# Adding the values' bias after the attention output is turned, on eight cores of one Trainium2 chip

## The chip, the cores and the metric

The kernel runs as one program on the 8 cores of one Trainium2 chip. Each core handles 512 of the 4 x 1024 tokens: core number divided by two gives the batch row, and the two cores of a row take alternate blocks of 128 tokens, so that the causal work is even. No core waits for another. The time is that of the slowest core, in device microseconds (us), and comparisons use the median of several executions. The engines of a core are TensorE (PE, with its weight loads PEld), VectorE (DVE), ScalarE (ACT), GpSimd (POOL) and SyncE (SP), which here issues all the transfers.

## What is computed

```
xn = layernorm(x)                                   # x: 4 x 1024 x 512
q, k, v = split(xn @ Wqkv + bqkv)                   # 16 heads of 32
attn = softmax(q k^T / sqrt(32) + ALiBi, causal)
s = concat_heads(attn @ v) @ Wo + bo
gate, up = split(xn @ dequant_fp4(gate_up))         # 2 x 1408
y = (silu(gate) * up) @ dequant_fp4(down)
out = x + s * silu(y / rms(y))
```

The rows of a softmax sum to one, so attn @ (v + bv) = attn @ v + bv, where bv is the last third of bqkv. The kernel keeps the values without their bias and adds bv to the attention output.

## The kernel before

**Number format.** Products run in float16 with every operand split into a rounded half ("hi") and the remainder ("lo"), three matmuls for one product. For what comes out of TensorE's transposes in the two PSUM banks `pt`, ScalarE rounds the hi half (`unit_to_hi`, L839) and VectorE then subtracts it to get the lo half (`unit_to_lo`, L1000). Each fill of a `pt` bank is a "unit"; units alternate between the two banks, and TensorE may fill a bank again only when the lo half of the unit two before is out (`unit_free`, L637, semaphore `unit_lo`).

**Main loop.** After a prologue (layernorm, the values, the first q and k, the first decoded weights) there are 64 attention steps, four a head: scores (L740), masked maximum on VectorE (L1062), exponent on ScalarE (L868), transposes of the probabilities (L647), their halves (L844, L1008), product with the values into `ops` (L760). Beside them TensorE runs the feed-forward's products (L655) in pieces that `fill_plan` deals out by their number of matmuls. All engines run lists that were written out ahead, in order, with semaphores between them.

**FP4 weights.** A batch of codes is decoded by VectorE in two halves (`decode`, L1011: L1031, L1032, L1036, L1039), the last operation of which is the shift L1044. GpSimd multiplies the identity by the scales (`lay_scales`, L534: L551), and TensorE multiplies codes by these diagonals into a `pt` bank (`turn_weights`, L665: L676). Every second one of these units is read in the same way as the others (L844, then L1008 with `wgu_sb` or `wqkv_sb` as its output); the rest go through a float32 copy (L881, L884, and the lo half on GpSimd at L532).

**GpSimd's other work.** Its list also holds the lo half of q and k (`qk_to_lo`, L521: L524), the lo half of the gated products (L574), powers for the norms (L578), and `head_out` (L557). Once a head, VectorE takes the reciprocal of the row sums and folds `ops` (L1070, L1071); GpSimd multiplies the two into `xo` (L562, 128 rows of 4 x 32), waits for its own result and adds the head's 32 values of bv, times V_SCALE (L566). After four heads TensorE turns 128 columns of `xo` (`turn_output`, L765, on `o_biased`), ScalarE rounds the hi half into `xoT` (`out_to_hi`, L846) and VectorE takes the lo half (`out_to_lo`, L1047, the row L1006). The last product (L774) with Wo follows the loop.

**bv's way in.** SP loads bv into `bv_sb` on all partitions (L465, 256 KB), behind the distances and ahead of the q and k weights of the later heads. GpSimd scales it (L600) between the last of its layernorm work and the first `lay_scales`.

Of the kernel before, what the change touches and what calls it, by code (L numbers as in the profile page):

```python
# [17 lines left out]
ALU = mybir.AluOpType  # L18
ACT = mybir.ActivationFunctionType
AX = mybir.AxisListType  # L20
F32 = mybir.dt.float32
# [4 lines left out]
P = 128  # L26
CORES = 8
HEADS, DH = 16, 32
HPG = P // DH
# [4 lines left out]
X_SCALE = 64.0  # L34
W_SCALE = 64.0
QK_SCALE = 16.0
V_SCALE = 64.0
# [8 lines left out]
def shape_constants(S, e):  # L46

    slopes = np.array(SLOPES, np.float32)

    a = np.arange(P)[:, None]  # L50
    col = np.arange(S)[None, :]
    pair, other, j = col // (2 * P), col // P % 2, col % P
    key = (2 * pair + np.where(other == 1, 1 - e, e)) * P + j
    query = (S // P - 2 + e) * P + a
    dist = np.where(key > query, -1e30, (key - query) * QK_SCALE * QK_SCALE).astype(np.float32)

    per_col = (1.0 / np.sqrt(DH)) / np.repeat(slopes.astype(np.float64), DH)
    qcol = (per_col.reshape(4, P).T * QK_SCALE).astype(np.float32)
    kcol = np.full((P, 4), QK_SCALE, np.float32)
    col = np.concatenate([qcol / (X_SCALE * W_SCALE), kcol / (X_SCALE * W_SCALE), qcol, kcol], axis=1)  # L60
    return {"dist": dist, "col": np.ascontiguousarray(col.astype(np.float32)),
            "ident": np.eye(P, dtype=np.float32)}

# [44 lines left out]
def gated_attention_ffn(nc, x, wqkv, colb_t, bv, wo, bo, gu_packed, gu_scales, dn_packed, dn_scales,  # L108
                        dist_t, col_t, ident_t, out):
    S, D = x.shape  # L110
    KT = D // P
    NT = S // P
    QT = NT // 2
    TQ = QT * P
# [87 lines left out]
    unit = {}  # L202
# [25 lines left out]
    with ExitStack() as ctx:  # L228
        def sb(name, shape, dt):
            return ctx.enter_context(nc.sbuf_tensor(name, shape, dt))  # L230

        def sem(name):
            return ctx.enter_context(nc.semaphore(name))
# [36 lines left out]
        dist = sb("dist", [P, S], F32)  # L270
        tf = sb("tf", [P, 2, 512], F32)
        th = sb("th", [P, 2, 512], F32)
        bv_sb = sb("bv_sb", [P, D], F32)

        code_region = sb("code_region", [P, GU_T * D // 8], U32)
        gu_in = code_region[:, :].rearrange("p (t w) -> p t w", t=GU_T)
# [5 lines left out]
        ored = sb("ored", [P, QT, DH], F32)  # L282
        ident = sb("ident", [P, P], F32)
        ident16 = sb("ident16", [P, P], F16)
        col = sb("col", [P, 16], F32)
        colb = sb("colb", [P, 8], F32)
        stats = sb("stats", [P, NT, 6], F32)
        mv = sb("mv", [P, NT, 2], F32)
# [13 lines left out]
        pt = [psum(f"pt{i}", 512) for i in range(2)]  # L302
# [50 lines left out]
        o_read = sem("o_read")  # L353
        rsum_done = sem("rsum_done")
        o_norm = sem("o_norm")
        o_biased = sem("o_biased")

        work_full = sem("work_full")
        v_hi = sem("v_hi")
# [77 lines left out]
        @block.sync  # L437
        def _(sp):
            def load_x(j):
                a, e = X_LOADS[j][0], X_LOADS[j][-1] + 1  # L440
                sp.dma_start(x_buf[:, a:e, :], x_t[:, a:e, :]).then_inc(x_in[j], 16)

            def load_w(piece):
                if piece == "v":
                    for k in range(KT):
                        sp.dma_start(wqkv_in[:, k, 2 * D:3 * D], wqkv[:, k, 2 * D:3 * D]).then_inc(wv_in[k], 16)
                else:
                    for c in (piece * P, D + piece * P):
                        sp.dma_start(wqkv_in[:, :, c:c + P], wqkv[:, :, c:c + P]).then_inc(w_in[piece], 16)

            load_x(0)
            load_x(1)
            sp.dma_start(ident[:, :], ident_t).then_inc(ident_in, 16)
            load_w("v")
            load_x(2)
            load_x(3)
            load_w(0)
            load_x(4)
            sp.dma_start(col[:, :], col_t).then_inc(small_in, 16)
            sp.dma_start(colb[:, :], colb_t).then_inc(small_in, 16)  # L460
            sp.dma_start(gu_in, gu_packed.bitcast(U32)).then_inc(gu_loaded, 16)
            sp.dma_start(scales_in[:, 0:GU_T * KT], gu_scales).then_inc(scales_loaded, 16)
            sp.dma_start(scales_in[:, GU_T * KT:], dn_scales).then_inc(scales_loaded, 16)
            sp.dma_start(dist[:, :], dist_t).then_inc(dist_in, 16)
            sp.dma_start(bv_sb[:, :], bv.partition_broadcast(P)).then_inc(bias_in, 16)  # L465
            for g in range(1, GROUPS):
                load_w(g)


            for h in range(HEADS):  # L470
                g, j = divmod(h, HPG)
                if h == DN_AT:
                    sp.wait_ge(codes, GU_BATCHES)
                    sp.dma_start(dn_in, dn_packed.bitcast(U32)).then_inc(dn_loaded, 16)
                    sp.dma_start(bo_sb, bo.partition_broadcast(P)).then_inc(bo_in, 16)
                if h == HEADS - 2:

                    sp.wait_ge(unit_full, unit["dec", DECS - 1] + 1)
                    sp.wait_ge(dec_lo, len(staged_no))
                    sp.dma_start(wo_in, wo).then_inc(wo_loaded, 16)  # L480
                if h >= 2:
                    sp.wait_ge(slot_full, QT * (h - 1))
                rows = slice(DH * j, DH * j + DH)
                places = [slice(DH * quarter, DH * quarter + DH) for quarter in range(4)]
                if j == 0:
                    sp.wait_ge(qk_hi, 3 * g + 2)
                    sp.wait_ge(qk_lo, 3 * g + 2)
                for quarter in range(4):
                    sp.dma_start(q4[places[quarter], h % 2, :], qk_nat[rows, g % 2, quarter // 2, 0:TQ]
                                 ).then_inc(q4_in[h % 2], 16)  # L490
                for quarter in (0, 2, 1, 3):
                    if j == 0 and quarter == 0:
                        sp.wait_ge(qk_hi, 3 * (g + 1))
                    if j == 0 and quarter == 1:
                        sp.wait_ge(qk_lo, 3 * (g + 1))
                    sp.dma_start(k4[places[quarter], h % 2, :], qk_nat[rows, g % 2, quarter % 2, TQ:TQ + S]
                                 ).then_inc(q4_in[h % 2], 16)

            sp.wait_ge(split_hi, SPLITS)
            sp.wait_ge(split_lo, SPLITS)  # L500
            x_own = x.rearrange("(n two p) d -> two p n d", two=2, p=P)[0]
            sp.dma_start(xres, x_own).then_inc(xres_in, 16)
            for n in range(QT):
                sp.wait_ge((res_even, res_odd)[n % 2], n // 2 + 1)
                sp.dma_start(out_t[:, n, :], xres[:, n, :]).then_inc(out_done, 16)
            sp.wait_ge(out_done, 16 * QT)

        @block.gpsimd
        def _(pool):
# [47 lines left out]
            def head_out(h):  # L557

                pool.wait_ge(rsum_done, h + 1)
                pool.wait_ge(o_read, h + 1)  # L560
                place = xo[:, :, h * DH:(h + 1) * DH]
                nc.gpsimd.tensor_tensor(place, ored[:, :, :], rsum[:, :].unsqueeze(2).broadcast_to([P, QT, DH]),  # L562
                                        ALU.mult).then_inc(o_norm, 1)
                pool.wait_ge(o_norm, h + 1)
                pool.wait_ge(bias_done, 1)
                nc.gpsimd.tensor_tensor(place, place, bv_sb[:, h * DH:(h + 1) * DH].unsqueeze(1).broadcast_to(  # L566
                    [P, QT, DH]), ALU.add).then_inc(o_biased, 1)

            def item(kind, i):
                if kind == "qk":  # L570
# [13 lines left out]
            def output_base(n):  # L584

                pool.wait_ge(gates_done, n + 1)
                if n == 0:
                    pool.wait_ge(xres_in, 16)
                    pool.wait_ge(bias_done, 2)
                nc.gpsimd.tensor_tensor(tf[:, n % 2, :], gates[:, n, :], bo_sb, ALU.mult).then_inc(bo_gated, 1)  # L590
                pool.wait_ge(bo_gated, n + 1)
                nc.gpsimd.tensor_tensor(xres[:, n, :], xres[:, n, :], tf[:, n % 2, :], ALU.add).then_inc(base_out, 1)
# [4 lines left out]
                if j >= 3:  # L597
                    normalise(tiles[1])
            pool.wait_ge(bias_in, 16)
            nc.gpsimd.tensor_scalar(bv_sb[:, :], bv_sb[:, :], V_SCALE, None, ALU.mult).then_inc(bias_done, 1)  # L600
            for q in range(4):
                lay_scales(0, q)
            qk_to_lo(0)
# [32 lines left out]
        def _(pe):  # L636
# [126 lines left out]
                    mm.then_inc(unit_used, 1)  # L763

            def turn_output(k):  # L765
                pe.wait_ge(o_biased, HPG * (k + 1))
                fill_transposes(unit["o", k], lambda n: xo[:, n, k * P:(k + 1) * P], QT)

            def project(n, blocks):
# [63 lines left out]
        def _(act):  # L833
# [5 lines left out]
            def unit_to_hi(u, dst, width, rows, scale=1.0):  # L839
                act.wait_ge(unit_full, u + 1)  # L840
                src = pt[u % 2][:, 0:width]
                if rows:
                    src = src.rearrange("p (k t) -> p k t", k=rows)
                nc.scalar.activation(dst, src, ACT.Copy, scale=scale).then_inc(unit_hi, 1)  # L844

            def out_to_hi(k):  # L846
                unit_to_hi(unit["o", k], xoT[:, 0, k, :], TQ, 0)

            def qk_out(i):
                buf, cols, t, g = qk_place(i)  # L850
# [124 lines left out]
        def _(dve):  # L975
# [69 lines left out]
                                            ALU.logical_shift_right).then_inc(codes, 1)  # L1045

            def out_to_lo(k):  # L1047
                unit_to_lo(unit["o", k], xoT[:, 1, k, :], xoT[:, 0, k, :], TQ, 0)

            def dec_to_lo(d):  # L1050
                if d not in staged_no:
# [209 lines left out]
```

## Time and profile before

| | us |
|---|---|
| median of 3 runs (261.33 to 261.48) | 261.47 |
| the profiled execution, whole | 260.92 |
| its span on the slowest core, first to last instruction | 259.1 |
| spans of the other cores | 257.5 to 259.1 |
| mean granted TensorE clock of that core | 0.986 |

The profiled execution is 0.55 us under the median, and 1.8 us of it lie outside the span. In the profile a row of the timeline gives start, duration, engine, line of the kernel, operation, output and inputs; the bracket is the time that the engine sat idle before the row and what ended that. The views that group instructions give durations as shortest, median and longest, in ns.

### The profile page before, as it was taken

To read this page: it belongs to the slowest core of one execution; us is meant where nothing else is said; L and a number is where in the kernel's file an instruction comes from. 1 tells how busy PE (TensorE), PEld (TensorE's weight loads), DVE (VectorE), ACT (ScalarE), POOL (GpSimd) and SP (SyncE) were. 2 spreads that over 40 slices of the span, in tenths; PEclk is the share of its full clock that TensorE was granted. 3 is DMA by queue.
4 is the path that set the end of the run, shared out by engine and by line. 5 is a ranking of instruction groups with operands and counts; after the bars stand their busy time and mean duration, and the time that the engine had idled before them with its cause. 6 is when DMAs were issued, how large, how long until landed. Compare 5 with 4: busy or idle time off the path is not lost.

```text
span 259.1 us, 5454 instructions; the slowest of 8 cores (257.5 to 259.1 us)
## 1 busy us (share of the span) xinstructions
PE 244.0 (94%) x1931; PEld 144.9 (56%) x1931; DVE 196.2 (76%) x430; ACT 175.1 (68%) x314; POOL 123.5 (48%) x141
## 2 busy tenths in 40 slices
PE   8498989999897999999999999999999999999993
PEld 3143544466564666656666666565666656666541
DVE  4558896677799998777878779897879668777244
ACT  3414457568978798866887887968686668678220
POOL 2013978806757366723145864656141140305782
PEclk9779999999999999999999999999999999999999
DMA  7899101220202020232011020202042110400004
GB/s 189 246 292 298 38 0 51 71 58 6 61 3 62 3 61 4 68 102 52 19 45 42 21 60 5 63 6 58 10 136 100 44 51 13 162 3 1 3 1 162
DMA packets 14763, 17.28 MB, mean 67 GB/s; under 512 B 3088, under 2 KB 9360, under 8 KB 14608
## 3 DMA queue, kind: packets, MB, share of 16 engines
q1 hardware_dynamic: 14736, 16.93, 22.7%
q8 instruction: 16, 0.26, 0.4%
q14 instruction: 11, 0.09, 0.1%
HBM read 9.58 MB, written 1.05 MB: 41 GB/s over the span
## 4 chain that ended last, share of the span: by engine, by line
PE 82%; ACT 5%; issue 4%; DVE 3%; DMA 3%; POOL 1%; SPq 1%; ACTq 0%; DVEq 0%; POOLq 0%
PE work L655 47%; PE pt L647 14%; PE ops L760 7%; PE longs L740 4%; PE pt L676 3%; DMA h_region<-in_wqkv 3%; PE work L693 2%; PE longs L774 2%; PE shorts L740 2%; ACT pt_sb L844 1%; PE work L774 1%; PE shorts L774 1%; POOL wgu_sb L532 1%; ACT wqkv_sb L837 1%; DVE pt_sb L1008 1%
## 5 line engine op out<-in xcount | busy, mean ns | idle before, releaser
L1008 DVE SCALAR_TENSOR_TENSOR pt_sb<-pt,pt_sb 128x512 f16<-128x512 f32 (+1 forms) x96 | 54.9, 598 | 26.9 <-ACT pt_sb L844 26.6
L655 PE MATMUL work<-xT,wgu_sb 128*128 128x512 f16 x264 | 64.5, 379 | 0.3 <-POOL wgu_sb L532 0.3
L844 ACT ACTIVATE pt_sb<-pt 128x512 f16<-128x512 f32 (+1 forms) x96 | 46.5, 517 | 13.5 <-PE pt L647 13.4
L868 ACT ACTIVATE scores_sb<-scores_sb,mn 128x256 f32<-128x256 f32 (+1 forms) x64 | 52.8, 825 | 2.5 <-DVE mn L1062 2.4
L647 PE MATMUL pt<-ident,scores_sb 128*128 128x128 f32 x320 | 46.1, 274 | 0.7 <-ACT x_region L881 0.4
L647 PEld LDWEIGHTS pt<-ident,scores_sb 128*128 128x128 f32 x320 | 37.3, 141 | 12.5 <-issue 3.3
L551 POOL TENSOR_TENSOR x_region<-ident,scales_in 128x512 f16<-128x512 f16 (+2 forms) x36 | 34.5, 969 | 20.4 <-DVE code_bits L1039 14.2
L655 PEld LDWEIGHTS work<-xT,wgu_sb 128*128 128x128 f16 x264 | 23.6, 98 | 21.7 <-issue 0.8
L655 PE MATMUL work<-xT,wqkv_sb 128*128 128x512 f16 x144 | 35.1, 379 | 0.6 <-issue 0.6
L1062 DVE CUSTOM_DVE_ANT_0 scores_sb<-longs,dist 128x1024 f32<-128x1024 f32 (+1 forms) x32 | 34.6, 1082 | 0.0
L655 PE MATMUL work<-wqkv_sb,h_region 128*128 128x512 f16 x132 | 31.4, 379 | 0.0
L760 PEld LDWEIGHTS ops<-vals,pt_sb 128*128 128x128 f16 x640 | 28.0, 97 | 4.5
L760 PE MATMUL ops<-vals,pt_sb 128*128 128x66 f16 x640 | 29.8, 193 | 0.0
L574 POOL TENSOR_TENSOR h_region<-th,h_region 128x512 f16<-128x512 f32 x11 | 12.7, 1158 | 34.5 <-ACT h_region L916 34.5
L655 PE MATMUL work<-wqkv_sb,xT 128*128 128x512 f16 x84 | 19.3, 380 | 1.1 <-DVE xT L1006 1.1
L655 PEld LDWEIGHTS work<-xT,wqkv_sb 128*128 128x128 f16 x144 | 13.1, 98 | 12.9 <-issue 0.8
L524 POOL TENSOR_TENSOR qk_nat<-tf,qk_nat 128x512 f16<-128x512 f32 x12 | 14.8, 1235 | 10.4 <-ACT qk_nat L863 10.4
L655 PEld LDWEIGHTS work<-wqkv_sb,h_region 128*128 128x128 f16 x132 | 12.0, 98 | 11.6
L1062 DVE CUSTOM_DVE_ANT_0 scores_sb<-shorts,dist 128x256 f32<-128x256 f32 (+1 forms) x32 | 17.6, 548 | 0.1
L740 PE MATMUL longs<-k,q 128*128 128x512 f16 x64 | 17.3, 353 | 0.0
L532 POOL TENSOR_TENSOR wgu_sb<-x_region,wgu_sb 128x512 f16<-128x512 f32 (+1 forms) x14 | 15.4, 1099 | 3.6 <-ACT wgu_sb L884 3.6
L562 POOL TENSOR_TENSOR xo<-ored,rsum 128x128 f32<-128x128 f32 x16 | 6.7, 420 | 20.0 <-DVE ored L1071 19.9
(86 smaller groups left out, 335.7 us busy)
## 6 DMA issues: line engine op xcount, KB each, us to landing
k<-qk_nat SPq DMA_DIRECT2D x64, 64.0 KB, 2.0
h_region<-in_wqkv SPq DMA_DIRECT2D x12, 256.0 KB, 7.1
q<-qk_nat SPq DMA_DIRECT2D x64, 32.0 KB, 1.9
x_region<-in_x SPq DMA_DIRECT2D x3, 512.0 KB, 9.5
x_region<-in_wo SPq DMA_DIRECT2D x1, 1024.0 KB, 5.5
x_region<-in_x SPq DMA_DIRECT2D x1, 1024.0 KB, 5.0
out<-x_region SPq DMA_DIRECT2D x4, 256.0 KB, 2.2
code_region<-in_gu_packed SPq DMA_DIRECT2D x1, 704.0 KB, 9.1
```

The costliest lines, as they stand in the source:

```text
L524: nc.gpsimd.tensor_tensor(qk_nat[:, buf, 1, cols], tf[:, i % 2, :], qk_nat[:, buf, 0, cols], ALU.subtract).then_inc(qk_lo, 1)
L532: nc.gpsimd.tensor_tensor(lo, staged[:, n % 2, 0:dec_width(d)], hi, ALU.subtract).then_inc(dec_lo, 1)
L551: nc.gpsimd.tensor_tensor(diag[k % 2][:, q * n * P:(q + 1) * n * P].rearrange("p (b e) -> p b e", b=n), ident16[:, :].unsqueeze(1).broadca ...
L574: nc.gpsimd.tensor_tensor(hT[i][:, 1, :], th[:, i % 2, :], hT[i][:, 0, :], ALU.subtract).then_inc(h_lo, 1)
L647: mm = nc.tensor.transpose(pt[u % 2][:, i * P:(i + 1) * P], source(i), ident[:, :])
L655: mm = nc.tensor.matmul(dst, *terms[i], start=(i == 0), stop=(i == n - 1))
L740: mm = nc.tensor.matmul(slots[s % 2][:, c:e], q4[:, h % 2, i * P:(i + 1) * P], k4[:, h % 2, c:e], start=True, stop=True)
L760: mm = nc.tensor.matmul(dst, pt_sb[:, place, c, b * P:(b + 1) * P], vals[:, t, h, :], start=(t == 0 and c == 0), stop=(t == 2 * i + 1 and ...
L844: nc.scalar.activation(dst, src, ACT.Copy, scale=scale).then_inc(unit_hi, 1)
L868: nc.scalar.activation(scores_of[n], scores_of[n], ACT.Exp, bias=mn[:, s % 4:s % 4 + 1], scale=-1.0).then_inc(exp_done, 1)
L1008: nc.vector.scalar_tensor_tensor(out=dst, in0=src, scalar=scale, in1=hi, op0=ALU.mult, op1=ALU.subtract).then_inc(unit_lo, 1)
L1062: nc.vector.tensor_tensor_reduce(scores_of[n], slots[s % 2][:, 0:WIDTH[n]], dist[:, S - WIDTH[n]:S], -SLOPES[s // QT] / QK_SCALE ** 2, 3e3 ...
```

## The change

The addition of bv moves from `xo`'s rows, where a feature is a column, to the turned output, where a feature is a partition and its bias one number per partition.

- SP loads bv as a column array `bvc`, 128 x 4, in 512 pieces of 4 bytes in place of 128 rows of 2 KB; `col` gets four more columns that hold V_SCALE.
- GpSimd scales it by one operation on 128 x 4 in place of one on 128 x 512, and signals `bv_done`. It now waits for `small_in` as well.
- `head_out` ends after the multiplication L562; the wait for its own result and the sixteen additions L566 are gone. TensorE's `turn_output` waits for `o_norm`.
- `out_to_hi` becomes Identity with `bvc` as a bias read from memory, and waits for `bv_done`. `out_to_lo` becomes (pt + bvc) - hi in one operation. Both run four times.

```diff
-        bv_sb = sb("bv_sb", [P, D], F32)
+        bvc = sb("bvc", [P, 4], F32)
...
-            sp.dma_start(bv_sb[:, :], bv.partition_broadcast(P)).then_inc(bias_in, 16)
+            with nc.allow_non_contiguous_dma("512 values, one per feature"):
+                sp.dma_start(bvc[:, :], bv.rearrange("(k p) -> p k", p=P)).then_inc(bias_in, 16)
...
                 nc.gpsimd.tensor_tensor(place, ored[:, :, :], rsum[:, :].unsqueeze(2).broadcast_to([P, QT, DH]),
                                         ALU.mult).then_inc(o_norm, 1)
-                pool.wait_ge(o_norm, h + 1)
-                pool.wait_ge(bias_done, 1)
-                nc.gpsimd.tensor_tensor(place, place, bv_sb[:, h * DH:(h + 1) * DH].unsqueeze(1).broadcast_to(
-                    [P, QT, DH]), ALU.add).then_inc(o_biased, 1)
...
             pool.wait_ge(bias_in, 16)
-            nc.gpsimd.tensor_scalar(bv_sb[:, :], bv_sb[:, :], V_SCALE, None, ALU.mult).then_inc(bias_done, 1)
+            pool.wait_ge(small_in, 32)
+            nc.gpsimd.tensor_tensor(bvc[:, :], bvc[:, :], col[:, 16:20], ALU.mult).then_inc(bv_done, 1)
...
-                pe.wait_ge(o_biased, HPG * (k + 1))
+                pe.wait_ge(o_norm, HPG * (k + 1))
...
-                unit_to_hi(unit["o", k], xoT[:, 0, k, :], TQ, 0)
+                u = unit["o", k]
+                act.wait_ge(bv_done, 1)
+                act.wait_ge(unit_full, u + 1)
+                nc.scalar.activation(xoT[:, 0, k, :], pt[u % 2][:, :], ACT.Identity,
+                                     bias=bvc[:, k:k + 1]).then_inc(unit_hi, 1)
...
-                unit_to_lo(unit["o", k], xoT[:, 1, k, :], xoT[:, 0, k, :], TQ, 0)
+                u = unit["o", k]
+                dve.wait_ge(unit_hi, split_no[u] + 1)
+                nc.vector.scalar_tensor_tensor(out=xoT[:, 1, k, :], in0=pt[u % 2][:, :], scalar=bvc[:, k:k + 1],
+                                               in1=xoT[:, 0, k, :], op0=ALU.add, op1=ALU.subtract).then_inc(unit_lo, 1)
```

GpSimd's list around the output of the seventh head (the lo half of decoded weights, L562, L566, the lo half of q or k, two diagonals), before:

```order
L532 TENSOR_TENSOR wgu_sb<-x_region,wgu_sb 128x256 [waits dec_hi]
L562 TENSOR_TENSOR xo<-ored,rsum 128x4x32 [waits o_read,rsum_done]
L566 TENSOR_TENSOR xo<-xo,bv_sb 128x4x32 [waits bias_done,o_norm]
L524 TENSOR_TENSOR qk_nat<-tf,qk_nat 128x512 [waits qk_hi]
L551 TENSOR_TENSOR x_region<-ident,scales_in 128x512 [waits codes] x2
L532 TENSOR_TENSOR wgu_sb<-x_region,wgu_sb 128x256 [waits dec_hi]
```

The same place in the changed kernel (its line numbers are 2 higher here):

```order
L534 TENSOR_TENSOR wgu_sb<-x_region,wgu_sb 128x256 [waits dec_hi]
L564 TENSOR_TENSOR xo<-ored,rsum 128x4x32 [waits o_read,rsum_done]
L526 TENSOR_TENSOR qk_nat<-tf,qk_nat 128x512 [waits qk_hi]
L553 TENSOR_TENSOR x_region<-ident,scales_in 128x512 [waits codes] x2
L534 TENSOR_TENSOR wgu_sb<-x_region,wgu_sb 128x256 [waits dec_hi]
```

The lo half of q and k stands directly behind the head's multiplication now. The lists of TensorE, VectorE, ScalarE and SP keep their rows and their order; only the shapes and operands named above differ.

## Rows read from the trace of the kernel before

**Rows 1.** The page's part on busy time by engine (us, share, instructions).

```profile
PE 244.0 (94%) x1931; PEld 144.9 (56%) x1931; DVE 196.2 (76%) x430; ACT 175.1 (68%) x314; POOL 123.5 (48%) x141
```

**Rows 2.** All instructions that touch bv_sb: ns shortest/median/longest, starts, forms.

```profile
L566 POOL TENSOR_TENSOR xo<-xo,bv_sb x16: 450/454/591, 70.9 to 243.5; 128x128 f32<-128x128 f32 x16
L465 SPq DMA_DIRECT2D bv_sb<-in_bv x1: 482/482/482, 15.0 to 15.0; - x1
L600 POOL TENSOR_SCALAR bv_sb<-bv_sb x1: 1812/1812/1812, 29.8 to 29.8; 128x512 f32<-128x512 f32 x1
```

**Rows 3.** The waits, whole span: engine, line, releaser: us, times, longest.

```profile
PE pt L676 <- DVE wgu_sb L1008: 2.1, 2, 1.6
...
PE work L655 <- POOL wgu_sb L532: 0.3, 1, 0.3
...
PEld pt L647 <- DVE pt_sb L1008: 0.2, 1, 0.2
```

**Rows 4.** The timeline of 142.3 to 145.4 us, around the seventh head's output.

```profile
142.46 0.62 ACT L863 CAST qk_nat<-tf 128x512 f16<-128x512 f32 x1
...
142.99 0.45 POOL L562 TENSOR_TENSOR xo<-ored,rsum 128x128 f32<-128x128 f32 x1
...
143.21 0.50 DVE L1039 SCALAR_TENSOR_TENSOR code_bits<-code_region,code_bits 128x256 uint32<-128x256 uint32 x1
...
143.51 0.52 POOL L566 TENSOR_TENSOR xo<-xo,bv_sb 128x128 f32<-128x128 f32 x1
143.75 0.57 DVE L1044 TENSOR_SCALAR code_bits<-code_bits 128x512 uint32<-128x512 uint32 x1
...
143.78 1.02 PE L655 MATMUL work<-xT,wqkv_sb 128*128 128x512 f16 x4
144.00 1.33 POOL L524 TENSOR_TENSOR qk_nat<-tf,qk_nat 128x512 f16<-128x512 f32 x1
...
144.24 0.41 DVE L1008 SCALAR_TENSOR_TENSOR wgu_sb<-pt,wgu_sb 128x256 f16<-128x256 f32 x1
...
144.80 0.27 PE L676 MATMUL pt<-x_region,code_bits 128*128 128x128 f16 x2
```

**Rows 5.** The timeline of 77.4 to 79.8 us, the longest wait of TensorE in the loop.

```profile
77.54 1.16 POOL L574 TENSOR_TENSOR h_region<-th,h_region 128x512 f16<-128x512 f32 x1 [2.06 <-ACT h_region L916]
77.56 1.42 DVE L1044 TENSOR_SCALAR code_bits<-code_bits 128x512 uint32<-128x512 uint32 x1
...
78.90 0.68 DVE L1008 SCALAR_TENSOR_TENSOR wgu_sb<-pt,wgu_sb 128x512 f16<-128x512 f32 x1
...
79.72 0.27 PE L676 MATMUL pt<-x_region,code_bits 128*128 128x128 f16 x2 [1.64 <-DVE wgu_sb L1008]
```

**Rows 6.** The timeline of 158 to 159.2 us, the shift L1044 with GpSimd idle.

```profile
158.55 0.43 DVE L1044 TENSOR_SCALAR code_bits<-code_bits 128x512 uint32<-128x512 uint32 x1
```

**Rows 7.** The timeline of 70.9 to 74.7 us, at the first head's addition.

```profile
71.22 0.56 DVE L1039 SCALAR_TENSOR_TENSOR code_bits<-raised,code_bits 128x256 uint32<-128x256 uint32 x1
...
74.01 0.87 ACT L844 ACTIVATE pt_sb<-pt 128x512 f16<-128x512 f32 x2
...
74.64 0.69 DVE L1008 SCALAR_TENSOR_TENSOR pt_sb<-pt,pt_sb 128x512 f16<-128x512 f32 x1
```

**Rows 8.** The timeline of 29.7 to 31.8 us, while GpSimd scales bv.

```profile
29.51 1.24 PE L655 MATMUL work<-xT,wqkv_sb 128*128 128x512 f16 x5
...
30.07 0.63 DVE L1155 CAST ident<-ident 128x128 f16<-128x128 f32 x1
...
30.88 0.78 ACT L856 ACTIVATE tf<-work,colb,col 128x512 f32<-128x512 f32 x1 [2.71 <-DVE colb L1157]
```

**Rows 9.** The timeline of 36.3 to 37.7 us, TensorE's first decoded weights.

```profile
37.51 0.38 PE L676 MATMUL pt<-x_region,code_bits 128*128 128x128 f16 x4 [0.70 <-issue]
```

**Rows 10.** ScalarE's timeline of 236.7 to 240.1 us, at the third turned output.

```profile
236.74 0.60 ACT L844 ACTIVATE xT<-pt 128x512 f16<-128x512 f32 x1 [0.60 <-PE pt L647]
237.23 0.68 ACT L920 ACTIVATE th<-work,rr 128x512 f32<-128x512 f32 x1
```

More of the change, by code:

```diff
@@ L59, in shape_constants @@
     kcol = np.full((P, 4), QK_SCALE, np.float32)
-    col = np.concatenate([qcol / (X_SCALE * W_SCALE), kcol / (X_SCALE * W_SCALE), qcol, kcol], axis=1)
+    col = np.concatenate([qcol / (X_SCALE * W_SCALE), kcol / (X_SCALE * W_SCALE), qcol, kcol,
+                          np.full((P, 4), V_SCALE, np.float32)], axis=1)
     return {"dist": dist, "col": np.ascontiguousarray(col.astype(np.float32)),
@@ L284, in gated_attention_ffn @@
         ident16 = sb("ident16", [P, P], F16)
-        col = sb("col", [P, 16], F32)
+        col = sb("col", [P, 20], F32)
         colb = sb("colb", [P, 8], F32)
@@ L355, in gated_attention_ffn @@
         o_norm = sem("o_norm")
-        o_biased = sem("o_biased")
+        bv_done = sem("bv_done")
         work_full = sem("work_full")
@@ L588, in output_base @@
                     pool.wait_ge(xres_in, 16)
-                    pool.wait_ge(bias_done, 2)
+                    pool.wait_ge(bias_done, 1)
                 nc.gpsimd.tensor_tensor(tf[:, n % 2, :], gates[:, n, :], bo_sb, ALU.mult).then_inc(bo_gated, 1)
```

## The prediction, written before the changed kernel ran

> **What bounds the kernel now.** I read the page's busy times first. TensorE is busy 244.0 of 259.1 us [rows 1], so the run is TensorE's list plus some 15 us in which it stands still, and most of those lie in the prologue and behind the last matmul. A relief of another engine is worth only what it takes out of a wait of TensorE; a hindrance costs only where it makes one. So the second view is that of the waits. In the loop TensorE waited for GpSimd once, 0.3 us, for the lo half of decoded weights, at the start. Its longest wait is for VectorE's row L1008, the lo half of decoded weights: twice, 2.1 us together [rows 3]. No wait of TensorE, ScalarE or VectorE names the addition L566. GpSimd is at 48% and has time to spare [rows 1]. What the addition leaves behind is therefore not a shorter path but another alignment of GpSimd's list with VectorE's, and the timeline has to say what that does.
>
> **How GpSimd and VectorE meet.** With GpSimd idle VectorE's shift L1044 takes 0.43 us [rows 6]. At 77.56 it took 1.42 us: GpSimd's L574 had started at 77.54 and ran to 78.70, and the shift ended at 78.98, 0.28 after it [rows 5]. At 143.75 it took 0.57: the addition L566 ended at 143.51 + 0.52 = 144.03, the shift at 144.32, 0.29 later [rows 4]. So a shift that meets a running GpSimd operation on SBUF ends 0.28 to 0.29 after that operation does. The other way round, L524 started at 144.00 while the shift was at work and ended at 145.33, 1.01 after the shift [rows 4]: who comes second stands until the first is through, and the queue goes by turns. The Trainium skill states the mechanism (SBUF — State Buffer, Who interferes with whom): VectorE's second SBUF port pair is GpSimd's too, an exclusive lock for whole instructions, and issue order decides who blocks. By that rule the trace agrees in both orders (1.42 against 0.43 us, and 1.33 for L524), and the rule speaks against removing a short operation when a long one moves into its place.
>
> **What the change does, part by part.** I sum against the profiled execution of 260.92 us.
>
> *The sixteen additions.* 16 x 0.454 us [rows 2] is 7.3 us of GpSimd, all beside TensorE's work; I cost the time itself at nothing. Of the sixteen places, one matters, the seventh head. Behind its addition stands L524, whose input has been ready since ScalarE's L863 ended at 142.46 + 0.62 = 143.08 [rows 4]. Without L566 it starts when L562 ends, 143.44. At that moment VectorE's L1039 (from 143.21) is waiting for L562 and comes first; it ends at 143.71 as before. Then L524 has its turn, and by the 1.01 above ends at 143.71 + 1.01 = 144.72. The shift L1044 starts at 143.75 as before, but now meets an operation of 1.2 us in place of the end of one of 0.5. It ends at 144.72 + 0.29 = 145.01 instead of 144.32: **0.69 us later**.
>
> Who waits for the shift? Next on VectorE is L1008 on `wgu_sb`, 144.24 + 0.41 = 144.65. TensorE's L676 at 144.80 needs that row, since it fills the bank that L1008 reads (`unit_free`). It starts 0.15 after L1008's end; at the wait the profile names as one for L1008, the distance is 79.72 - (78.90 + 0.68) = 0.14 [rows 5]. TensorE's matmuls before it were through feeding at 143.78 + 4 x 0.216 = 144.64 (0.216 us is the pace of a 512-column matmul: (1.24 - 0.38)/4 from the five at 29.51, the last of which lasts 0.38 [rows 8]). So L676 is already held for about 0.15 here, which the view of waits does not list, and there is no slack at all: VectorE's 0.69 passes to TensorE whole. Nothing behind gives it back. No later wait of TensorE is on an engine that runs ahead on its own; what VectorE, ScalarE and the transfers do next is released by TensorE and moves with it. Term: **+0.69**.
>
> *The other fifteen.* At the first head the addition also lengthened L1039, 0.56 where it would take 0.42 to 0.43, so VectorE is 0.13 ahead without it. That lead ends at 74.64, where L1008 starts 0.03 after ScalarE's half is out (74.01 + 0.60) [rows 7]. At the other places GpSimd's next row waits for someone else, or it meets none of VectorE's rows on two SBUF operands. 0.
>
> *GpSimd's scaling of bv*, 1.81 us at 29.83 [rows 2]. The cast L1155 beside it took 0.63 us for 128 columns, more than the shift needs for 512 [rows 6, 8]. With a tiny operation there, it is some 0.4 faster, and the biases of q and k (L1157, behind it) are ready before TensorE's product. ScalarE's L856 then starts just after the five matmuls end, 29.51 + 1.24 = 30.75, say at 30.79, not 30.88 [rows 8]. From there a chain of ScalarE, VectorE and GpSimd leads to TensorE's 0.70 wait at 37.51 [rows 9], so I take **-0.09**, bounds 0 and -0.13 (all of 30.88 - 30.75).
>
> *The load of bv.* Issued at 15.0, used at 29.8 [rows 2]: 14.8 us for either form to land in. The weights behind it in SP's queue are those of later heads. 0; only a load that took over 14.8 us would hold the first diagonals.
>
> *Reading the turned output.* The hi half goes from 0.60 to what a pointer costs: L920, with its scale in memory, takes 0.68 from PSUM, L856, with bias and scale, 0.78 [rows 8, 10]. I take 0.69, +0.09 each, bounds 0 and +0.18. By the Trainium skill's figure (ScalarE: Activation LUTs, What ACT_TABLE_LOAD costs), about 93 ns for each such operand, the term would be the same 0.09. VectorE's lo half was 0.69 as a subtraction and is a row of L1008's kind, 0.68 to 0.69 [rows 5, 7]: 0. Of four places one is on the path: at 236.74 ScalarE runs on without a gap [rows 10] to the probabilities whose lo half TensorE awaits (the wait of 0.2 us) [rows 3]. The others have some tenths of slack, the last over two us. Term: **+0.09**, bounds 0 and +0.18.
>
> **Sum:** 260.92 + 0.69 - 0.09 + 0.09 = 261.61; on the median of 261.47, which lies 0.55 above the profiled execution, **262.16, say 262.2 us**.
>
> **Rivals.**
>
> *Faster, or no slower: the meeting at 77.5 goes the other way* (261.2 us). There GpSimd came first by 0.02 [rows 5]. If VectorE comes 0.02 earlier, the shift takes 0.43 instead of 1.42 and TensorE's 1.64 shrinks by 1.0. For it: the 0.13 gained at 71.2 points that way. Against it: 74.64 cuts that lead to at most 0.03, and a start 0.03 behind a release looks like the bare handing over, so I think nothing is left. It decides from 0.02 us on. With the 0.69 paid as well this is 262.16 - 1.0 = 261.2; without that, 260.5. Chance 0.15: 0.06 for 261.2, 0.09 for what lies at 260.5.
>
> *No change* (261.5): the change does what it says, but L524 falls where it harms nothing, or TensorE's L676 was not held by L1008, and the relief of an engine at 48% buys nothing. For it: no view of waits lists L676 at 144.8. Against it: the 0.15 above. Chance 0.16.
>
> *GpSimd keeps the turn* (262.5): L524 follows L562 without letting L1039 in; then L1039 ends at 143.44 + 1.16 + 0.28 = 144.88 and the shift 0.43 later, 145.3, a delay of 1.0. Against it: in rows 4 L1039 did get its turn, 0.28 after L562's end. Chance 0.07, with anything that the load or the new waits might add.
>
> **How the numbers follow.** The forecast has 0.62. Its own range is 262.0 to 262.4 with the bounds above and some 0.1 of measurement. The range is 261.2 to 262.7: it takes in no change and the third rival, and leaves out the kinds of faster below 261.2. About 0.2% (0.5 us) is what a measurement of this kernel tells from none. The forecast's 0.7 lies near that bound: I give 0.88 of it and all of the third rival to slower, 0.55 + 0.07 = 0.62; the no-change case, the rest of the forecast and the 261.2 of the first rival to same, 0.16 + 0.07 + 0.06 = 0.29; the 260.5 is faster, 0.09.
>
> **What would show it.** In the changed kernel's trace, near 143.4, L524 (there L526) directly behind the head's multiplication; the shift behind it at some 1.27 us, not 0.57; the lo half on `wgu_sb` 0.7 late; a wait of TensorE before its codes of some 0.85, where 0.15 was. The shift at 77.5 still 1.4 us. ScalarE's first L856 right behind TensorE; its halves of the turned output 0.69. GpSimd about 9 us less busy. Wrong would be: TensorE's rows after 145 no later than before; or a shift at 77.5 of 0.43.

## The result, and the profile after

| | before | changed |
|---|---|---|
| median of 4 runs | 261.48 us (261.33 to 261.9) | 262.74 us (262.34 to 262.93) |
| ratio of the changed kernel to the one before | | 1.0043, 95% interval 1.0027 to 1.0059 |
| profiled execution | 260.92 us | 262.34 us |
| its span, slowest core | 259.1 us | 260.6 us |

The change costs 1.26 us; the interval of the ratio, times 261.5, runs from 0.7 to 1.5. The forecast was 262.2, 0.7 more than before: the sign is right and the size too small. The measured median, 262.74, lies at the upper end of the range (262.7), 0.04 above it. Lines have moved by a few numbers in the changed kernel: the shift is L1047 there, the halves L843 and L1011, the codes' matmul L675, the transposes L646, the readings of the turned output L849 and L1053.

The page's busy times (us, share, instructions), changed kernel:

```profile
PE 243.6 (93%) x1931; PEld 144.8 (56%) x1931; DVE 196.9 (76%) x430; ACT 175.5 (67%) x314; POOL 114.5 (44%) x125
```

GpSimd is 9.0 us less busy than in [rows 1] and nobody gained from it. The waits of TensorE that concern the change (us, times, longest):

```profile
PE pt L675 <- DVE wgu_sb L1011: 2.8, 3, 1.6
...
PEld pt L646 <- DVE pt_sb L1011: 0.6, 1, 0.6
...
PE pt L646 <- DVE pt_sb L1011: 0.4, 1, 0.4
```

Against [rows 3] the lo half of decoded weights now stops TensorE three times, not two, and 0.7 us more; and the lo half of the probabilities stops it for 0.6 where 0.2 stood. These are two new losses, 0.7 and 0.4, in two places. Busy times by stretch say the same. Columns: start and end, length, busy us (x instructions) of PE, PEld, DVE, ACT and POOL, granted clock, DMA share, GB/s. Kernel before, the two stretches that hold the two places:

```profile
143.00:146.50 3.50, 3.50 (x37) 2.25 (x36) 3.43 (x8) 2.87 (x7) 3.42 (x6) 1.00 0.10 25
...
236.00:242.00 6.00, 6.00 (x65) 3.99 (x64) 3.45 (x7) 4.10 (x9) 5.14 (x6) 1.00 0.01 1
```

Changed kernel:

```profile
143.00:146.50 3.50, 2.82 (x31) 1.78 (x30) 3.43 (x8) 2.34 (x6) 3.13 (x5) 1.00 0.11 28
146.50:236.00 89.50, 89.08 (x789) 56.78 (x788) 70.94 (x163) 67.79 (x124) 29.28 (x35) 1.00 0.18 51
236.00:242.00 6.00, 5.59 (x58) 3.74 (x56) 3.63 (x7) 4.85 (x11) 4.25 (x5) 1.00 0.01 1
```

TensorE loses 0.68 in the first stretch and 0.41 in the last, and in the 89.5 us between them its busy time is 89.08 in both kernels. The granted clock is full in all of them.

**The seventh head.** Timeline of the changed kernel, to be read beside [rows 4] (this core runs 0.28 us later by its own start):

```profile
143.27 0.45 POOL L564 TENSOR_TENSOR xo<-ored,rsum 128x128 f32<-128x128 f32 x1
...
143.49 0.50 DVE L1042 SCALAR_TENSOR_TENSOR code_bits<-code_region,code_bits 128x256 uint32<-128x256 uint32 x1
...
143.68 1.33 POOL L526 TENSOR_TENSOR qk_nat<-tf,qk_nat 128x512 f16<-128x512 f32 x1
144.03 1.26 DVE L1047 TENSOR_SCALAR code_bits<-code_bits 128x512 uint32<-128x512 uint32 x1
...
144.07 1.02 PE L654 MATMUL work<-xT,wqkv_sb 128*128 128x512 f16 x4
...
145.22 0.41 DVE L1011 SCALAR_TENSOR_TENSOR wgu_sb<-pt,wgu_sb 128x256 f16<-128x256 f32 x1
...
145.77 0.27 PE L675 MATMUL pt<-x_region,code_bits 128*128 128x128 f16 x2 [0.68 <-DVE wgu_sb L1011]
```

The lo half of q or k stands where the addition stood. VectorE's row got its turn in between, the GpSimd operation ended at 145.01, the shift 0.28 after it at 145.29. TensorE's four matmuls were fed at 144.07 + 4 x 0.216 = 144.93, and its codes start at 145.77, 0.84 later, where 0.15 was before.

**The third turned output.** Kernel before, the rows that follow [rows 10]:

```profile
237.80 0.94 ACT L868 ACTIVATE scores_sb<-scores_sb,mn 128x768 f32<-128x768 f32 x1
...
238.62 0.60 ACT L844 ACTIVATE pt_sb<-pt 128x512 f16<-128x512 f32 x1
...
240.00 0.20 PEld L647 LDWEIGHTS pt<-ident,scores_sb 128*128 128x128 f32 x2 [0.21 <-DVE pt_sb L1008]
```

Changed kernel, first turned output (two rows), then the third:

```profile
225.30 0.63 PE L646 MATMUL pt<-ident,xo 128*128 128x128 f32 x4
...
226.03 0.69 ACT L849 ACTIVATE xT<-pt,bvc 128x512 f16<-128x512 f32 x1 [0.66 <-PE pt L646]
...
238.05 0.69 ACT L849 ACTIVATE xT<-pt,bvc 128x512 f16<-128x512 f32 x1 [0.94 <-PE pt L646]
...
238.63 0.68 ACT L923 ACTIVATE th<-work,rr 128x512 f32<-128x512 f32 x1
238.77 0.75 DVE L1053 SCALAR_TENSOR_TENSOR xT<-pt,bvc,xT 128x512 f16<-128x512 f32 x1 [1.35 <-ACT xT L849]
239.20 0.93 ACT L871 ACTIVATE scores_sb<-scores_sb,mn 128x768 f32<-128x768 f32 x1
...
240.03 0.60 ACT L843 ACTIVATE pt_sb<-pt 128x512 f16<-128x512 f32 x1
...
241.40 0.20 PEld L646 LDWEIGHTS pt<-ident,scores_sb 128*128 128x128 f32 x2 [0.64 <-DVE pt_sb L1011]
```

The operation takes 0.69, as forecast. But ScalarE idles 0.94 us ahead of it, where before, and at the first output, it idles 0.60 and 0.66. So the reading costs not only its pointer but also its start, and the wait of the weight load grows from 0.21 to 0.64.

**All cores.** The records of the trace have ns. I took three kinds of number from them on every core: TensorE's *hold* at a place (the distance of two matmuls' starts less the pace, 216 ns behind a 512-column one, 110 behind a transpose), the *loop* (from the first codes matmul to the last matmul of all), and the start of each reading of turned output behind its last transpose. Cores agree within some 20 ns in the holds and 0.1 us in the loop:

| us | before | changed | difference |
|---|---|---|---|
| hold ahead of the first codes (37.5) | 0.866 | 0.781 | -0.085 |
| hold at 78 | 1.80 | 1.80 | 0 |
| hold at 98 | 0.63 | 0.63 | 0 |
| hold at 144 | 0.150 | 0.855 | +0.705 |
| hold at 240 | 0.135 | 0.565 | +0.430 |
| loop | 217.22 | 218.34 | +1.12 |
| starts of the four readings | 0.309 x4 | 0.370, 0.370, 0.649, 0.370 | |

The sum is 0.705 + 0.430 - 0.085 = 1.05 us of the 1.26. The other 0.2 us is in none of these places; 1.05 lies inside the interval.

On the chip that ran e1 to e4 below, the loop of cores 4 to 7 was 1.1 to 1.8 us longer than that of cores 0 to 3, so their rows are of cores 0 to 3 and their totals bear less.

### The profile page after: what moved, and what is told of

Its sections match the earlier page's. It is cut to its first block, busy times and chain, and to the rows that moved or that the text cites. A ratio compares the mean times of both kernels' runs of the same rounds, so it can differ in the third digit from the quotient of the medians.

```text
span 260.6 us, 5427 instructions; the slowest of 8 cores (259.1 to 260.6 us)
## 1 busy us (share of the span) xinstructions
PE 243.6 (93%) x1931; PEld 144.8 (56%) x1931; DVE 196.9 (76%) x430; ACT 175.5 (67%) x314; POOL 114.5 (44%) x125
## 3 DMA queue, kind: packets, MB, share of 16 engines
HBM read 9.32 MB, written 1.05 MB: 40 GB/s over the span
## 4 chain that ended last, share of the span: by engine, by line
PE 78%; ACT 6%; DVE 5%; issue 4%; DMA 3%; POOL 2%; SPq 1%; ACTq 0%; DVEq 0%; POOLq 0%
PE work L654 44%; PE pt L646 13%; PE ops L759 6%; PE longs L739 4%; DMA h_region<-in_wqkv 3%; PE pt L675 3%; PE longs L773 2%; DVE pt_sb L1011 2%; PE work L692 2%; PE shorts L739 2%; ACT pt_sb L843 2%; PE work L773 1%; PE shorts L773 1%; POOL wgu_sb L534 1%; ACT wqkv_sb L836 1%
## 5 line engine op out<-in xcount | busy, mean ns | idle before, releaser
L1011 DVE SCALAR_TENSOR_TENSOR pt_sb<-pt,pt_sb 128x512 f16<-128x512 f32 (+1 forms) x96 | 54.8, 598 | 26.2 <-ACT pt_sb L843 25.8
L843 ACT ACTIVATE pt_sb<-pt 128x512 f16<-128x512 f32 (+1 forms) x96 | 46.7, 518 | 13.0 <-PE pt L646 12.9
L646 PE MATMUL pt<-ident,scores_sb 128*128 128x128 f32 x320 | 46.1, 274 | 1.1 <-DVE pt_sb L1011 0.4
L646 PEld LDWEIGHTS pt<-ident,scores_sb 128*128 128x128 f32 x320 | 37.3, 141 | 13.0 <-issue 3.3
L526 POOL TENSOR_TENSOR qk_nat<-tf,qk_nat 128x512 f16<-128x512 f32 x12 | 14.6, 1223 | 12.5 <-ACT qk_nat L866 12.5
L675 PE MATMUL pt<-x_region,code_bits 128*128 128x128 f16 x132 | 13.0, 218 | 3.8 <-DVE wgu_sb L1011 2.8
```

The lines of the kernel that those rows point to most:

```text
L526: nc.gpsimd.tensor_tensor(qk_nat[:, buf, 1, cols], tf[:, i % 2, :], qk_nat[:, buf, 0, cols], ALU.subtract).then_inc(qk_lo, 1)
L646: mm = nc.tensor.transpose(pt[u % 2][:, i * P:(i + 1) * P], source(i), ident[:, :])
L675: mm = nc.tensor.matmul(pt[u % 2][:, b * P:(b + 1) * P], codes_of, diag[k % 2][:, block * P:(block + 1) * P], start=True, stop=True)
L1011: nc.vector.scalar_tensor_tensor(out=dst, in0=src, scalar=scale, in1=hi, op0=ALU.mult, op1=ALU.subtract).then_inc(unit_lo, 1)
```

## The experiments

Each loss has more than one theory. At 144: the removal of the seventh addition alone (the forecast), or GpSimd's other list. At 240: the pointer, the second semaphore wait that the reading got, or the place of the reading in ScalarE's list. The ratios are to the kernel before as it ran beside each group: 262.93 for e1 to e4, 261.9 for e5 to e8, 261.68 for e9 and e10.

| | hold at 37.5 | at 144 | at 240 | loop | us | ratio to before |
|---|---|---|---|---|---|---|
| before | 0.87 | 0.15 | 0.135 | 217.22 | | |
| changed | 0.78 | 0.855 | 0.565 | 218.34 | 262.74 | 1.0043 |
| e1, dead seventh addition | 0.78 | 0.09 | 0.566 | 217.56 | 263.54 | 1.0019, 0.9997 to 1.0040 |
| e2, only the additions gone | 0.866 | 0.855 | 0.135 | 217.92 | 263.51 | 1.0019, 1.0004 to 1.0035 |
| e3, `bv_done` awaited once | 0.78 | 0.853 | 0.383 | 218.15 | 264.15 | 1.0041, 1.0018 to 1.0065 |
| e4, dead additions but the seventh | 0.78 | 0.856 | 0.565 | 218.33 | 264.47 | one run |
| e5, four early waits | 0.78 | 0.855 | 0.286 | 218.05 | 262.32 | one run |
| e6, second wait in the kernel before | 0.87 | 0.15 | 0.473 | 217.54 | 261.68 | one run |
| e9, short scaling, before | 0.779 | 0.15 | 0.135 | 217.20 | 262.11 | one run |
| e10, changed, one turn | 0.78 | 0.01 | 0.565 | 217.48 | 261.98 | 1.0012, 0.9997 to 1.0026 |
| e7, before, three waits | 0.865 | 0.15 | 0.135 | 215.63 | 259.88 | 0.9922, 0.9908 to 0.9936 |
| e8, changed, three waits, `bv_done` once | 0.78 | 0.01 | 0.37 | 215.71 | 260.16 | 0.9935, 0.9920 to 0.9949 |

### The place at 144: the seventh addition put back, dead (e1)

```diff
+                if h == 6:
+                    pool.wait_ge(o_norm, h + 1)
+                    nc.gpsimd.tensor_tensor(spare[:, :, :], place, place, ALU.add)
```

> The changed kernel, with one operation of GpSimd put back: behind the seventh head's multiplication, waiting for it, an addition of the old size (128x128), into a tile that nobody reads. Theory (one meeting on the shared ports at the seventh head): the shift behind it takes 0.57 us again instead of 1.27, TensorE's hold before the weights' codes near 144 us goes back from 0.85 to 0.15, and the time falls by 0.7 us against the changed kernel, to about 262.0 (0.5 above the kernel before). Rival (the loss is spread over the sixteen places, or comes from the fused reading of the turned output alone): the hold stays at 0.85 and the time at 262.7.

```profile
143.85 0.46 POOL L569 TENSOR_TENSOR spare<-xo 128x128 f32<-128x128 f32 x1
144.09 0.51 DVE L1051 TENSOR_SCALAR code_bits<-code_bits 128x512 uint32<-128x512 uint32 x1
...
144.27 1.34 POOL L527 TENSOR_TENSOR qk_nat<-tf,qk_nat 128x512 f16<-128x512 f32 x1
```

(Timeline of e1; L1051 is the shift.) One operation of 0.46 us whose result nobody reads, and the shift takes 0.51, not 1.26; the loop is 0.78 shorter than the changed kernel's. What the addition did for the kernel was to keep GpSimd's long operation behind the shift.

### The removal alone (e2), and the other fifteen (e4)

e2 is the kernel before with this cut, so bv is never added to its output:

```diff
-                pool.wait_ge(o_norm, h + 1)
-                pool.wait_ge(bias_done, 1)
-                nc.gpsimd.tensor_tensor(place, place, bv_sb[:, h * DH:(h + 1) * DH].unsqueeze(1).broadcast_to(
-                    [P, QT, DH]), ALU.add).then_inc(o_biased, 1)
```

> The kernel before without the sixteen additions and nothing else changed (bv is loaded and scaled but never added; TensorE's turn waits for the multiplication). Theory: the seventh head's meeting alone, +0.7 us against the kernel before, about 262.2; TensorE's hold near 144 us 0.85; the wait near 240 us stays at 0.14 over the pace. Rival (the removal relieves GpSimd and the loss comes from the new reading of the output): 261.3 to 261.5 and a hold of 0.15.

The hold at 144 is 0.855 and no other hold of the loop has moved: loop +0.70 against the kernel before. e4 is e1 with `if h != 6`:

> The changed kernel with fifteen of the sixteen operations of the old size put back, all but the seventh head's. Theory: GpSimd is as busy as before but for one operation, and the hold near 144 us is still 0.85 us, since only the seventh place matters; the time is that of the changed kernel, 262.3 to 262.9. Rival (GpSimd's load as a whole sets where it stands): the hold changes by more than 0.1.

Fifteen additions, 6.8 us of GpSimd's time, cost nothing and save nothing: the loop is that of the changed kernel. (The one total, 264.47, is above the 262.3 to 262.9 expected; only the rows of cores 0 to 3 bear here.) The load on GpSimd does not matter here, one meeting does.

### The turn given by a wait (e10)

```diff
+                if s in (30,) and bits_at[s][1] == 1:
+                    pool.wait_ge(codes, bits_at[s][0] + 1)
```

> The changed kernel, in which GpSimd at step 30 (the seventh head) also waits until the shift has finished its batch of codes before it takes up the lo half of q or k; nothing else is changed. If the whole 0.70 us at 144 is the shift standing behind that lo half, TensorE's hold there goes from 0.855 to at most 0.15 (0.09 in the run with a dead addition), the seventh shift takes 0.43 us, the hold at 240 stays 0.565 and the loop is about 217.6 us, 0.7 to 0.8 shorter than the changed kernel: ratio to the kernel before about 1.001 to 1.002. If the lo half of q or k was itself needed soon, its 0.5 us of delay appears as a new wait of TensorE for L526 and the loop stays over 218.

```profile
142.57 0.43 DVE L1049 TENSOR_SCALAR code_bits<-code_bits 128x512 uint32<-128x512 uint32 x1
...
142.92 0.42 DVE L1013 SCALAR_TENSOR_TENSOR wgu_sb<-pt,wgu_sb 128x256 f16<-128x256 f32 x1
143.08 1.16 POOL L526 TENSOR_TENSOR qk_nat<-tf,qk_nat 128x512 f16<-128x512 f32 x1 [0.82 <-DVE code_bits L1049]
...
143.48 0.27 PE L677 MATMUL pt<-x_region,code_bits 128*128 128x128 f16 x2
```

GpSimd now idles 0.82 us, both operations take their undisturbed time (0.43 and 1.16, not 1.26 and 1.33), and TensorE's hold is 0.01: loop -0.86. The 0.82 of GpSimd costs nothing; TensorE has no new wait for L526.

### ScalarE's reading at 240 (e3, e5, e6)

e3 is the changed kernel with the wait for the bias taken out of each reading:

```diff
+                act.wait_ge(bv_done, 1)
                 for s in range(LAST + 1):
...
-                act.wait_ge(bv_done, 1)
                 act.wait_ge(unit_full, u + 1)
```

> The changed kernel, with ScalarE's wait for bv_done taken once, ahead of the main loop, and not ahead of each of the four readings of a turned output. Theory A (the second wait is a row of its own on ScalarE and costs 0.06 us at each reading, and 0.34 at the third, where TensorE waits): the readings start 0.31 us after TensorE's last transposition as before, TensorE's hold near 240 us falls from 0.57 to 0.23 over the pace (0.14 before, and 0.09 for the pointer), the time falls by 0.34 to about 262.4. Theory B (the late start at the third reading belongs to the bias pointer): the third still starts 0.65 after the transposition and the hold stays near 0.57.

The four starts are 0.310 again, so the late start came with the second wait. But the hold fell to 0.383, not to 0.23, and the total, 1.0041, doesn't tell e3 from the changed kernel. ScalarE's next row is late instead, by 0.15:

```profile
236.20 0.69 ACT L848 ACTIVATE xT<-pt,bvc 128x512 f16<-128x512 f32 x1 [0.60 <-PE pt L646]
...
236.94 0.69 ACT L922 ACTIVATE th<-work,rr 128x512 f32<-128x512 f32 x1
```

(L922 starts 0.74 behind the reading, L923 in e5 below 0.58.) So the delay sits at a place in the list: counted from its first record (from 0), waits that have a record of their own included, record 443 is the reading itself in the changed kernel and L922 in e3. A wait before an operation has no record; a second one does, at 0.308, and the operation follows 0.061 later. Two runs tell the place from the operation. e5 adds four waits that are long fulfilled ahead of the loop of the changed kernel; two of them leave a record, so that the reading becomes record 445:

```diff
+                for k in range(KT):
+                    act.wait_ge(wv_in[k], 16)
                 for s in range(LAST + 1):
```

> The changed kernel, with four more waits of ScalarE ahead of the main loop, all on transfers that landed long before, so that everything behind them stands four rows later in ScalarE's list. Theory A (the 0.28 us by which the third reading starts late belongs to a place in the list: the 443rd of ScalarE's rows started 0.34 late in the changed kernel, and 0.35 late in the run with one wait, where it was another row): the third reading, now the 447th, starts 0.37 after the last transposition like the other three, and TensorE's hold near 240 us falls from 0.57 to 0.29. Theory B (it belongs to the third reading's surroundings, its pointer or GpSimd's power beside it): still 0.65 and 0.57.

```profile
236.33 0.69 ACT L849 ACTIVATE xT<-pt,bvc 128x512 f16<-128x512 f32 x1 [0.66 <-PE pt L646]
236.91 0.68 ACT L923 ACTIVATE th<-work,rr 128x512 f32<-128x512 f32 x1
...
239.68 0.20 PEld L646 LDWEIGHTS pt<-ident,scores_sb 128*128 128x128 f32 x2 [0.36 <-DVE pt_sb L1013]
```

More waits, and it is faster: the third reading starts at 0.370 like the others and the hold is 0.286. e6 is the kernel before, with no pointer, with a second fulfilled wait at each reading:

```diff
+                    act.wait_ge(const_done, 1)
```

> The kernel before, with one more wait ahead of each reading of a turned output, on a semaphore set at the start; no pointer and no other change. Theory A (row count and place): the readings start 0.37 after the last transposition in place of 0.31, the third 0.65, as in the changed kernel, with a duration of 0.60; TensorE's hold near 240 us goes from 0.14 to 0.48. Theory B (the pointer makes the late start): 0.37 at all four, hold 0.20.

```profile
237.27 0.60 ACT L844 ACTIVATE xT<-pt 128x512 f16<-128x512 f32 x1 [0.94 <-PE pt L647]
...
240.53 0.20 PEld L647 LDWEIGHTS pt<-ident,scores_sb 128*128 128x128 f32 x2 [0.55 <-DVE pt_sb L1009]
```

The same late start, 0.94 of idle time, with the operation at its old 0.60. The term at 240 is thereby taken apart: 0.061 for the record of the second wait, 0.279 for record 443 (0.649 - 0.370; e5 took away 0.279 of hold), 0.09 for the pointer (0.565 - 0.473, and 0.687 - 0.597 in the operation). By the Trainium skill (ScalarE: Activation LUTs, What ACT_TABLE_LOAD costs) each such operand adds about 93 ns; the trace agrees, with 687 - 597 = 90.

### The start (e9)

```diff
-            nc.gpsimd.tensor_scalar(bv_sb[:, :], bv_sb[:, :], V_SCALE, None, ALU.mult).then_inc(bias_done, 1)
+            nc.gpsimd.tensor_scalar(bv_sb[:, 0:4], bv_sb[:, 0:4], V_SCALE, None, ALU.mult).then_inc(bias_done, 1)
```

> The kernel before, with GpSimd's scaling of bv_sb cut to its first 4 columns; the rest of bv stays unscaled, all sixteen additions L566 and the 256 KB load remain. The question is where the 0.08 us comes from by which the changed kernel reaches its first diagonals and codes sooner. Theory A, the prediction's: the long scaling at 29.8 holds VectorE's cast L1155 and with it the first pointers of ScalarE; with a short one TensorE's gap before its first codes falls from 0.86 to 0.78 us on all cores, nothing else in the loop changes (hold at 144 0.15, at 240 0.13, loop 217.2), and the cast takes clearly under 0.6 us. Theory B, the load: 256 KB in long rows against 512 small pieces makes the difference, so the gap stays 0.86. Total 261.4 by A, 261.5 by B, which only the cores' rows can tell apart.

```profile
30.00 0.49 POOL L600 TENSOR_SCALAR bv_sb<-bv_sb 128x4 f32<-128x4 f32 x1
...
30.23 0.22 DVE L1155 CAST ident<-ident 128x128 f16<-128x128 f32 x1
...
30.95 0.78 ACT L856 ACTIVATE tf<-work,colb,col 128x512 f32<-128x512 f32 x1 [2.63 <-PE work L655]
```

The cast takes 0.22, not the 0.63 of [rows 8], ScalarE's L856 idles 2.63 us and waits for TensorE alone, where it idled 2.71 for the biases, and the first hold is 0.779 with the 256 KB load in place: the whole -0.085 comes from the scaling, none of it from the load.

### The same cause used the other way (e7, e8)

The shift in [rows 5] is the largest meeting of this kind, and the shift at 97.35 is another (1.31 us beside L524 of 97.22). If waiting for the shift is free for GpSimd, both should go. e7 is the kernel before with e10's wait at steps 8, 14 and 30; e8 is the changed kernel with the same and e3's edit.

> The kernel before, with GpSimd made to wait at three steps (8, 14 and 30) for the shift of that step's decoding before it takes the lo half that is next on its list, so that VectorE's shift comes first. Theory (turns on the shared ports cost TensorE there): the three shifts take 0.43 us in place of 1.42, 1.31 and 0.57; TensorE's holds of 1.80, 0.63 and 0.15 over the pace fall by 1.0, 0.6 and 0.15, and the stretch from the first codes to the last matmul by 1.7 us; the time by 1.7, to 259.8 where the kernel before is at 261.5. Rival (another wait takes their place: the hold is set by ScalarE or the lo halves that GpSimd now gives later): less than 0.5 us.

> The changed kernel with both repairs: the wait for bv_done taken once, and GpSimd's three waits for the shift. Theory: the holds near 78, 98 and 144 us fall from 1.80, 0.63 and 0.85 to 0.8, 0 and 0; the one near 240 is 0.38 as in the run with one wait; with the 0.08 us won at the start the time is 0.2 us above that of the kernel before with the same three waits, and 1.5 below the kernel before. Rival (the seventh head's loss is not the shift's): 0.7 above instead.

e7's timeline, at 78 and at 98:

```profile
79.34 0.43 DVE L1046 TENSOR_SCALAR code_bits<-code_bits 128x512 uint32<-128x512 uint32 x1
...
79.84 1.16 POOL L574 TENSOR_TENSOR h_region<-th,h_region 128x512 f16<-128x512 f32 x1 [2.58 <-DVE code_bits L1046]
...
80.51 0.38 PE L678 MATMUL pt<-x_region,code_bits 128*128 128x128 f16 x4 [0.64 <-DVE wgu_sb L1010]
...
98.19 0.43 DVE L1046 TENSOR_SCALAR code_bits<-code_bits 128x512 uint32<-128x512 uint32 x1
...
98.69 1.16 POOL L524 TENSOR_TENSOR qk_nat<-tf,qk_nat 128x512 f16<-128x512 f32 x1 [1.49 <-DVE code_bits L1046]
```

TensorE's wait of 1.64 is 0.64 and the one at 98 is gone: the two holds fell by 1.00 + 0.63 = 1.63, 0.04 comes back at one matmul behind the first, and the loop is 1.59 us shorter. The third wait gained nothing in the kernel before. Its place in GpSimd's list is behind the seventh addition, and it is the addition that the shift meets:

```profile
143.72 0.52 POOL L566 TENSOR_TENSOR xo<-xo,bv_sb 128x128 f32<-128x128 f32 x1
143.95 0.57 DVE L1046 TENSOR_SCALAR code_bits<-code_bits 128x512 uint32<-128x512 uint32 x1
```

The shift still takes 0.57 and the hold is still 0.15, where 0.43 and 0 were expected. In e8 the addition is gone, the same wait gives a shift of 0.43 and a hold of 0.01; the hold at 240 is 0.37, as in e3. Both kernels beat the two of this study: 0.9922 and 0.9935, and neither interval holds 1. With the three waits, and `bv_done` awaited once, the change costs 0.08 in the loop (0.23 more at 240, 0.14 less at 144) and gives 0.085 back ahead of it; the medians 259.88 and 260.16 have overlapping intervals. So most of what the change cost was not in the work that it moved but in two things that came with it: whom it let meet whom at 144, and the second wait at 240.

## Why the prediction was right or wrong, point by point

- **What bounds the kernel**: right. GpSimd's 9.0 us bought nothing, and e4 shows that its load is without effect.
- **The seventh head, +0.69**: right, measured 0.705; the shift took 1.26 to 1.27 (forecast 1.27), the lo half came 0.7 late, the hold was 0.855 (forecast 0.85). e1 and e10 show it from two sides. By the Trainium skill's rule (SBUF — State Buffer, Who interferes with whom), an exclusive lock for whole instructions, the shift would wait for the end of the long operation; the runs agree but for 0.15 us, as the shift ends 0.28 after that operation and takes 0.43 alone. "Nothing behind gives it back" held over the 89.5 us between the two places.
- **The fifteen others, 0**: right (e4).
- **The scaling of bv, -0.09**: right, measured -0.085, and by the cast (e9).
- **The load of bv, 0**: right. It landed after 8.3 us, of 14.8 allowed:

```profile
bvc<-in_bv SPq DMA_DIRECT2D x1, 2.0 KB, 8.3
```

- **Reading the turned output, +0.09 with bounds 0 and +0.18**: this is the term that was mis-sized. It was 0.43. The pointer's 0.09 is in it as forecast, and the place was the right one. Left out were the second wait of each reading, 0.06, and the late start of record 443, 0.28, which the added records brought onto the path. The new wait for `bv_done` stands among the changes but was costed at nothing: ScalarE's list was taken to keep its rows, and it does keep its operations, but has 466 records where it had 462. The bounds came from the duration of the operation alone. VectorE's lo half, costed at 0, took 0.751 and not 0.692; it lies beside ScalarE's work.
- **The rivals**: the meeting at 77.5 did not flip; the shift took 1.42 in both kernels, with GpSimd first by about 0.02. The lead of 0.13 was cut off as argued. *GpSimd keeps the turn* (262.5) is nearer to the measured time than the forecast is, but not what happened: L1042 had its turn, and L526 ended 0.28 ahead of the shift. *No change* fell on the hold that the view of waits does not list.
- **The size**: 0.69 - 0.09 + 0.09 = 0.69 was forecast, 0.705 - 0.085 + 0.43 = 1.05 is in the records. The chance for slower (0.62) rested on a forecast near the bound of 0.5; with the term at its true size it would have been higher.

## What to carry to other kernels

Before a short GpSimd operation is removed, look at what stands behind it in its list and which VectorE operation on SBUF will then run beside that one. Where VectorE's row feeds TensorE and GpSimd's does not, let GpSimd wait for VectorE's: two such waits took 1.6 us off the loop of the kernel before, and one took 0.86 off that of the changed kernel. Such a wait has to stand ahead of the operation that VectorE's row meets; the third one of e7 stood behind it and gained nothing. And a wait added to an instruction that already has one is not free on an engine whose chain ends at TensorE: here 0.06 us, and 0.28 more where it moved the list.

## What the hardware showed that I had not expected

- **ScalarE's record 443.** It starts late in every kernel in which its start can be told: 0.341 behind the record before it in the changed kernel and e6 (behind the same record of a wait it is 0.061 elsewhere), 0.354 in e3. In the kernel before it is a semaphore record behind L920, at 0.287, and hides under L920. In e5 it is the reading of an accumulator, which starts 0.477 behind its operation everywhere, so nothing shows. Record 187, 256 records earlier, does the same: in the changed kernel it starts 0.341 behind the record of a wait, and record 185 at 0.062; in e5, where the list stands two further, that same operation is record 187 and starts at 0.338, on all cores. The page lists transfers of kind "instruction", and one of 8 KB begins within 1.1 us behind each of the two records, on all cores of all twelve traces. For record 443, on core 0, it is at 237.70 us in the changed kernel (the record at 236.75), 237.23 in the one before (236.61), 235.50 in e5 (235.45), so it moves with the record. That points to the place where ScalarE takes up newly fetched instructions, but this is argued, not shown: no run changed the fetching. The line of the transfers for 237.5 to 238.0 us of the changed kernel, core 0:

```profile
q14 instruction: 1, 0.01, 3.8%
```

- **A second wait has its own record** and 0.061 us between it and the operation (e3, e5, e6).
- **A bias read from memory costs VectorE too**: (pt + bvc) - hi takes 0.751 where pt - hi takes 0.692.
- **A dead operation can speed a kernel up**: e1's loop is 0.78 us shorter than that of the changed kernel.
